# The weights' low halves and the sums of an attention kernel, as 32-column tiles, taken every second step

### What is the reference?

```python
qk = jnp.einsum('nlhd,nshd->nhls', q, k)
a = jax.nn.softmax(qk, axis=-1)
o = jnp.einsum('nhls,nshd->nlhd', a, v).reshape(bs, q_len, NH * DH)
return o @ Wo + bo
```

### What does the change do?

The ring of places for the weights' halves grows from eight pairs to sixteen; part of the places of `pl` lie in the memory of `keep.x1` and `keep.a`, which the attention writes only at its end. In `values`, the matmuls of 128 columns on `ph` are still done in every step. The 32-column matmuls (low halves, then sums) are left out in even steps, and in odd steps are done for the eight pairs of both steps, so that `pv_done` counts eight pairs at once. The number of matmuls stays the same.

```diff
-RING = 8
+RING = 16
...
-        ph, pl = (m.sb(n, [P, RING, 2, T], F16) for n in ("ph", "pl"))
+        ph, pl_own = m.sb("ph", [P, RING, 2, T], F16), m.sb("pl", [P, RING - 2 * TT, 2, T], F16)
+
+        pl = [pl_own[:, i, :, :] for i in range(RING - 2 * TT)] + [
+            rows[:, t, :].bitcast(F16).rearrange("p (e t) -> p e t", t=T) for rows in (keep.x1, keep.a) for t in range(TT)]
...
-                step = range(SP * d, SP * (d + 1))
-                for s in step:
+
+                for s in range(SP * d, SP * (d + 1)):
                     if s % QP == 0:
                         pe.wait_ge(v_in[s // QP], 16 * (h + 1))
                     pe.wait_ge(pl_ready, h * HP + s + 1 + RING)
...
-
-                for s in step:
+                if d % 2 == 0:
+                    return
+                both = range(SP * (d - 1), SP * (d + 1))
+                for s in both:
                     for e in range(2):
                         for c in range(2):
                             to = slice(e * DH + c * 32, e * DH + (c + 1) * 32)
                             nc.tensor.matmul(acc[to, 0, :], vs[:, 2 * s + e, c * 32:(c + 1) * 32],
-                                             pl[:, s % RING, e, :], start=False, stop=(s == HP - 1),
+                                             pl[s % RING][:, e, :], start=False, stop=(s == HP - 1),
                                              tile_position=(0, to.start))
 
-                for s in step:
+                for s in both:
...
                     last.then_inc(pv_done, 1)
```

More of the change, by code:

```diff
@@ L794, in pair @@
                     dve.wait_ge(ph_ready, h * act_highs(HP) + act_highs(s + 1))
-                nc.vector.tensor_tensor(pl[:, s % RING, :, :], pf[:, s % FULL, :, :], ph[:, s % RING, :, :],
+                nc.vector.tensor_tensor(pl[s % RING], pf[:, s % FULL, :, :], ph[:, s % RING, :, :],
                                         ALU.subtract).then_inc(pl_ready, 1)
@@ L883, in values @@
                             nc.tensor.matmul(acc[to, 0, :], vs[:, 2 * s + e, c * 32:(c + 1) * 32],
-                                             pl[:, s % RING, e, :], start=False, stop=(s == HP - 1),
+                                             pl[s % RING][:, e, :], start=False, stop=(s == HP - 1),
                                              tile_position=(0, to.start))
-                for s in step:
+                for s in both:
                     if s == 0:
                         pe.wait_ge(acc_read, h * 2 + 2)
-                    for n, (p, half) in enumerate((p, half) for p in (ph, pl) for half in range(2)):
-                        last = nc.tensor.matmul(acc[n * 32:(n + 1) * 32, 1, :], ones[:, :], p[:, s % RING, half, :],
+                    for n, (p, half) in enumerate((p, half) for p in (ph[:, s % RING, :, :], pl[s % RING]) for half in range(2)):
+                        last = nc.tensor.matmul(acc[n * 32:(n + 1) * 32, 1, :], ones[:, :], p[:, half, :],
                                                 start=(s == 0), stop=(s == HP - 1), tile_position=(0, n * 32))
```

### What does the profiler show before the change?

One profiled execution on the slowest core, in us unless ns is written; L12 is line 12 of the kernel. 1 busy time (PEld: TensorE's weight loads), 2 busy tenths in 40 slices (PEclk: granted clock), 3 DMA queues, 4 the chain that ended last, 5 costly groups with the idle time before them and its releaser, 6 DMA issues. The chain is left out here.

```text
span 2586.1 us, 39416 instructions
## 1 busy us (share of the span) xinstructions
PE 2406.6 (93%) x14143; PEld 1015.6 (39%) x14143; DVE 1977.2 (76%) x1976; ACT 1596.5 (62%) x1962; POOL 684.4 (26%) x477
## 2 busy tenths in 40 slices
PE   7999999999999799999999999999857778978988
PEld 3333333333333244444444444444312324434444
DVE  5777777777777788888988888896669982259876
ACT  5555555555564478777878878785354432138884
POOL 1455555565564300000000000000059960020001
PEclk9999999999999899999999999999879898989999
DMA  6245644654452873343424333331240004168993
GB/s 244 82 151 172 197 146 146 194 178 147 157 160 89 199 213 105 90 109 86 113 76 120 97 99 98 97 102 45 99 164 1 0 8 188 49 234 339 378 363 126
DMA packets 177959, 366.02 MB, mean 142 GB/s; under 512 B 19490, under 2 KB 90275, under 8 KB 174179
## 3 DMA queue, kind: packets, MB, share of 16 engines
q1 hardware_dynamic: 176290, 360.75, 43.9%
q0 software_dynamic: 1280, 4.20, 0.5%
q10 hardware_dynamic: 322, 0.21, 0.0%
HBM read 254.24 MB, written 106.68 MB: 140 GB/s over the span
## 5 line engine op out<-in xcount | busy, mean ns | idle before, releaser
L452 DVE TENSOR_REDUCE kv_mx<-kv_s 128x1024 f32 (+1 forms) x512 | 595.3, 1217 | 224.5 <-PE kv_s L488 224.5
L795 DVE TENSOR_TENSOR at_pl<-at_pf,at_ph 128x1024 f16<-128x1024 f32 x512 | 613.2, 1223 | 116.4 <-ACT at_ph L742 107.5
L748 ACT ACTIVATE at_pf<-at_st 128x1024 f32<-128x1024 f32 x512 | 497.5, 1025 | 189.6 <-PE at_st L913 162.7
L912 PE MATMUL at_st<-keep_big,at_k_cur 128*128 (+1 forms) x1024 | 390.7, 382 | 12.3 <-DMA at_k_one<-kd 9.8
L913 PE MATMUL at_st<-keep_big,at_k_one 128*128 (+1 forms) x1024 | 389.3, 380 | 0.0
L742 ACT ACTIVATE at_ph<-at_pf 128x1024 f16<-128x1024 f32 x256 | 272.9, 1066 | 0.0
L1090 POOL MEMSET mi_xp<- 128x24 f32 x1 | 0.1, 124 | 946.6 <-POOLq L60 946.6
L876 PE MATMUL at_acc<-at_ph,at_vs 128*128 128x512 f16 x1024 | 242.4, 379 | 2.7 <-DVE at_pl L795 2.6
L368 POOL TENSOR_TENSOR kv_ksl<-kv_kf,kv_ksh 128x512 f16<-128x512 f32 x128 | 147.7, 1154 | 247.2 <-ACT kv_ksh L396 247.2
L1015 PE MATMUL kv_kp<-first_ch,first_wkh 128*128 128x512 f16 x512 | 195.4, 382 | 4.5 <-DVEq L434 4.5
L1015 PE MATMUL kv_kp<-first_ch,first_wkl 128*128 128x512 f16 x512 | 195.2, 381 | 0.0
(11 more groups left out here) (349 smaller groups left out, 3884.5 us busy)
## 6 DMA issues: line engine op xcount, KB each, us to landing
keep_big<-gate_up SPq DMA_DIRECT2D x17, 2048.0 KB, 10.0
at_k_cur<-kd SPq DMA_DIRECT2D x128, 256.0 KB, 3.9
at_vs<-vd SPq DMA_DIRECT2D x64, 512.0 KB, 3.9
vd<-kv_vs SPq DMA_DIRECT2D x15, 2048.0 KB, 7.7
kv_tf<-wpack SPq DMA_DIRECT2D x21, 1024.0 KB, 6.3
keep_big<-down SPq DMA_DIRECT2D x17, 1024.0 KB
first_cf<-ctxT SPq DMA_DIRECT2D x16, 1024.0 KB, 13.2
at_k_one<-kd SPq DMA_DIRECT2D x64, 256.0 KB, 4.4
```

Of the source, the lines that this page charges most:

```text
L452: nc.vector.reduce_max(mx[:, bass.ds(g * (NH * TT) + 2 * (m - TT), 2)], s1[:, m % 3, :, :], AX.X).then_inc(s1_max, 1)
L748: nc.scalar.activation(pf[:, s % FULL, :, :], st[:, s % HP % NST, :, :], ACT.Exp, scale=SCORE).then_inc(pf_ready, 1)
L795: nc.vector.tensor_tensor(pl[:, s % RING, :, :], pf[:, s % FULL, :, :], ph[:, s % RING, :, :], ALU.subtract).then_inc(pl_ready, 1)
L912: nc.tensor.matmul(st[:, w % NST, e, :], k_cur[:, tile], qh[:, q], start=True, stop=False)
```

### What were the times without the change?

| what | value |
|---|---|
| time, median of 3 runs | 2584.44 us (2575.2 to 2588.73) |
| the profiled execution's time | 2587.88 us |
| its span | 2586.1 us |
| granted clock of TensorE, mean | 0.974 |
| busy: TensorE matmul (PE) | 2406.6 us, 93% |
| busy: VectorE (DVE) | 1977.2 us, 76% |
| busy: ScalarE (ACT) | 1596.5 us, 62% |
| VectorE, low halves (L795), 512 instructions | 613.2 us, mean 1223 ns |
| ScalarE, exponentials (L748), 512 instructions | 497.5 us, mean 1025 ns |

### What was predicted before the run?

The prediction took TensorE to bound the attention; 19 to 32 us of stall against 13 us of saved passages left 6 to 19 us lost. It forecast 2595 us, 2579 to 2607 in 8 of 10 cases.

### Did it help?

Slower: a run takes 0.52% more time than it did.

The changed kernel took 2598.94 us (median of 7 runs, 2592.93 to 2602.43) against 2584.44 us, which is the median of seven runs too: a ratio of 1.0052, with a 95% interval of 1.0038 to 1.0067. The medians lie 14.5 us apart. The profiled executions differ by less, 2597.0 us of span against 2586.1.

The account below looks back on a forecast made before the run.

Parts of the forecast that it names:

- a passage between 128 and 32 columns: In TensorE's attention step: switching from 128-column to 32-column matmuls loses about 0.1 us, the way back about as much.
- 64 passages each way: In every second attention step both passages go: 0.2 us in each of 64 pairs of steps, together 13 us gained.
- VectorE's fourth low half: Odd step's fourth pair: TensorE wants its low half 9.9 us after the first score, VectorE delivers it at 10.1.
- a chain which starts from the scores themselves: ScalarE's and VectorE's work on an odd step's pairs: started from those scores, ending at 10.1 us, shortened by nothing.
- the stall: TensorE's wait for an odd step's fourth low half: 0.3 to 0.5 us in each of 64 cycles, 19 to 32 us.
- the ring of sixteen: Sixteen places for the weights' halves: removes none of the loss, because the wait is for data, not for a place.
- the three bands: Chances for the whole kernel: faster by over 0.5% 0.12, within 0.5% 0.48, slower by over 0.5% 0.40.

### Why was the prediction right, and which terms were off?

The forecast was 2595 us (2579 to 2607), and 2598.94 was measured. The main cause: TensorE comes for a low half before VectorE has made it. With the 32-column work moved out of every even step, TensorE reached the fourth pair of an odd step about 9.9 us after that step's first score, and its low half was done at 10.16 us. The wait for it stood ahead of the high-half matmuls, which don't read it. With that wait moved to the matmuls that do read the low half, and all else as changed, the kernel took 2571.62 us; as changed it took 2598.94, and before the change 2584.44 (2585.94 on the chip of that run). With the wait kept where it was, but the high halves of an odd step put behind all its 32-column work, so that this low half is wanted later, it took 2573.56 us.

- The prediction said that TensorE bounds the attention and that a passage between 128 and 32 columns costs 0.1 us, so that 64 passages each way saved give 13 us. This held: with the passages of a step doubled from two to four, a step took 0.22 us more (0.11 a passage, 2612.63 us in all), and with the wait moved a cycle of two steps, eight pairs, took 14.04 us in place of 14.25, 13.8 us over the 64 cycles. The Trainium skill, TensorEngine Tiling (Array Packing), under Key Properties, says "Mode switching requires drain" and that a change of tile alone is no such switch. The trace agrees: a passage between 128 and 32 columns costs 0.11 us, while low halves to sums, both in 32 columns, shows no idle load.
- It said that VectorE's fourth low half comes at 10.1 us and is wanted at 9.9, and that a chain which starts from the scores themselves can't be hurried. The trace showed 10.16 us, and the wait on that very pair.
- It put the stall at 0.3 to 0.5 us in each of 64 cycles, 19 to 32 us. In an ordinary cycle it measured 0.27 us, under the range: the low half was 0.22 us late, and for the signal and the restart of the weight load, terms that no row had a price for, 0.05 us was left, from the end of the subtraction to the load. In one cycle of eight it was 0.87: VectorE's scaling of the two finished heads, 0.6 us, falls between the third pair's subtraction and the fourth's. That instruction was in the kernel before and cost nothing there, because TensorE came 1.9 us later; the prediction had left it out. Summed over two heads the stall is 115.13 - 112.30 = 2.8 us (as changed, and with the wait moved), and up to the first exponential of the last odd step the two traces differ by 21.8 us. That this lies within 19 to 32 is luck: the two errors in size cancelled.
- It left out the end of the attention. The last step's scores have nothing behind them to overlap with, the low halves of the last pairs set the end, and after the last of them TensorE now has 32-column work of eight pairs to do where it had four. From the last odd step's first exponential to the first matmul of the output projection it is 14.80 us after and 11.44 before, 3.4 us lost. About 1.7 of it is the work of the four pairs more (eight groups of four tiles, 0.214 us each) and 1.6 a lower clock, told of in the last section.
- It said that the ring of sixteen changes nothing. With the places alone the kernel took 2586.24 us, ratio 1.0006 (0.9995 to 1.0017).

In the traces the attention grew by 11.2 us (from the first score to the first matmul of the output projection, 920.55 to 931.78 us): 7.9 up to the first exponential of the last odd step, which is stall less saved passages, and 3.4 behind it, a term that the forecast lacked. So it is in part luck that 2595 came so near. The medians differ by 14.5 us. The 3 us between are about what the profiled execution of the kernel before, 2587.88 us, lies above its median; behind that point the kernel took 790.6 us before and 789.9 as changed. Of the three bands the forecast gave the highest chance, 0.48, to a change within 0.5%; the ratio of 1.0052 lies just outside, in the slower band, which had 0.40, and its interval, 1.0038 to 1.0067, reaches into both.

### What carries over to other kernels?

When work of a saturated engine is batched, the total can shrink, but the moments at which it asks for its inputs move: check, from the start of the cycle, the time of each demand against the time of each delivery, and not the averages. Here low halves that came 0.2 us too late, and 0.8 in one cycle of eight, cost 22 us, more than the 14 us that the batches brought. Put each wait directly ahead of the instruction that reads the data; the one that stood a few matmuls early cost nothing in the steady steps of the kernel before, where there was slack, and became the limit once the order changed.

### What did the runs show of the hardware?

At the end of the attention TensorE's granted clock fell to the lower of its two levels. Busy time by engine, kernel after, three stretches:

```profile
1798.00:1802.00 4.00, 1.86 (x6) 0.34 (x6) 3.25 (x4) 0.00 (x0) 0.00 (x0) 0.94 0.00 0
1802.00:1805.00 3.00, 3.00 (x29) 1.09 (x32) 0.00 (x0) 0.00 (x0) 0.00 (x0) 0.51 0.00 0
1805.00:1807.00 2.00, 2.00 (x40) 0.83 (x32) 0.00 (x0) 0.00 (x0) 0.00 (x0) 1.00 0.00 0
```

TensorE had been busy for 1.86 of 4 us, waiting for the last low halves; then the granted clock was 0.51, about 1.2 of 2.4 GHz, for about 3 us, just where the batch of eight pairs was to be worked off:

```profile
1802.16 1.90 PE L888 MATMUL at_acc<-keep_x,at_vs 128*32 128x512 f16 x16
1803.85 1.58 PE L888 MATMUL at_acc<-keep_a,at_vs 128*32 128x512 f16 x16
1805.26 0.38 PE L896 MATMUL at_acc<-at_ph,at_ones 128*32 128x512 f16 x2
```

The low halves of eight pairs took 3.10 us, from 1802.16 to 1805.26. At the full clock those of four pairs take 0.87 (with the wait moved, from 1077.80 to 1078.67), and so eight 1.74: 1.36 us lost. The last two high halves ahead of them lost 0.28 more: 0.81 us to the first low half, where the kernel before took 0.53. In the kernel before the clock stayed at 1.00 at the same place, though TensorE was busy there for only 1.76 of 3 us (1790 to 1793), and with the wait moved too, after 2.17 of 4 (1774 to 1778). With the high halves of an odd step put last it fell again: TensorE was busy for 2.50 of 4 us (1774 to 1778) and for 1.39 of the next 2, and in the 3 us behind them the granted clock was 0.55. So in two of these four traces a late input cost its wait and then a slower engine behind it. What decides between them is not shown.
